# Attention scores from stacked f32r parts, two heads in two halves of the array, three banks for transposed tiles

### What is the reference?

```python
x  = L0_attn_x                                  # (4, 1024, 256)
xn = layernorm(x)
# attention: 16 heads of 16 columns, rotary embedding on q and k
q, k, v = rope(split(xn @ Wq + bq)), rope(split(xn @ Wk + bk)), split(xn @ Wv + bv)
w       = softmax(einsum('bhnd,bhmd->bhnm', q, k) / sqrt(256), axis=-1)
attn    = merge(einsum('bhnm,bhmd->bhnd', w, v)) @ Wo + bo
# experts: each of 8 takes its 1024 best tokens of 4096
scores  = softmax(xn @ Wr); G, idx = top_k(scores.T, 1024)
ffn     = zeros.at[idx].add(G * (gelu(xn[idx] @ W1 + b1) @ W2 + b2))
out     = x + attn + ffn
```

### What does the change do?

- q and k are split into two f32r parts, not three bf16 ones, and the products of the scores are three terms of 16 rows (48), not six (96). The maxima are two more rows, not three.
- Two of the four heads of a group stand in partitions 0 to 63 and two in 64 to 127, and the order of heads alternates between them. A unit issues one transposed tile, two pairs of a transposed tile and half a score tile, the weighted sum, one more such pair, and half a score tile.
- Transposed tiles rotate through three PSUM banks, not two; the weighted sum has one bank, not two, and its transposes go through a slot among the score tiles.
- 24 score tiles come ahead of the first unit, not 16, and the first group's other 8 run two to a unit.
- Loads of a group's parts are issued in four pieces, and constants (ones, tables of the routing) are made during the first stage.

```diff
@@ -43,9 +43,13 @@
 QT = S // P
 HALF = S // 2
 VW = 32
-TERMS = ((0, 0), (0, 1), (1, 0), (0, 2), (2, 0), (1, 1))
+TERMS = ((0, 0), (0, 1), (1, 0))
 SROWS = DH * len(TERMS)
-MROWS = 3
+MROWS = 2
+HP = 2
+ROWS = P // HP
+HEAD_OF = (2, 0, 3, 1)
+T_ORDER = (2, 0, 1, 3)
...
-        self.qst = sb("qst", [P, 2, 2, HG, HALF], BF16)
-        self.kst = sb("kst", [P, 2, HG, 2, HALF], BF16)
+        self.qst = sb("qst", [P, 2, 2, HG // HP, HALF], F32R)
+        self.kst = sb("kst", [P, 2, HG // HP, 2, HALF], F32R)
...
-    LOADS = 3 * len(TERMS)
-
-    def load(self, sp, b, hg, par, which=range(LOADS)):
-        heads = slice(hg * HG, (hg + 1) * HG)
+    PIECE = HP * len(TERMS)
+    EARLY = 3 * PIECE
+    Q0, K0, K1, Q1 = range(PIECE), range(PIECE, 2 * PIECE), range(2 * PIECE, 3 * PIECE), range(3 * PIECE, 4 * PIECE)
...
             pool.wait_ge(s_pool, 3)
             pool.tensor_copy(keep.tail[:, :, E], tid_i[:, :]).then_inc(s_const, 1)
             pool.tensor_copy(e_f[:, :], e_i[:, :]).then_inc(s_const, 1)
+            def fill(hp):
+                pool.memset(stacks.kst[hp * ROWS + ROWS // 2:(hp + 1) * ROWS, :, :, :, :].bitcast(F32), 1.0).then_inc(s_ones, 1)
+
+            pool.wait_ge(s_const, 2)
+            fill(0)
+            pool.wait_ge(s_ones, 1)
+            pool.memset(stacks.values[:, :, :, :, DH], 1.0).then_inc(s_one, 1)
...
 
             dve.wait_ge(s_w, 16 * NW)
+            dve.tensor_reduce(member[:, :], keep.ident[:, :].rearrange("p (c e) -> p e c", e=E), AX_X, ALU.add)                .then_inc(s_group, 1)
...
 
             def remainder(t, r, w):
                 dve.wait_ge(s_q1, t * 2 + (w + 1))
-                if not (isinstance(t, int) and t == 0):
-                    dve.wait_ge(s_q3, t * 2 + (w - 1))
-                dve.tensor_tensor(rest[:, w, :], qr[:, r % 2, w, :], parts[:, r % 2, w, 0, :], ALU.subtract).then_inc(s_r1, 1)
-
-            def third(t, r, w):
-                dve.wait_ge(s_q2, t * 2 + (w + 1))
-                dve.tensor_tensor(parts[:, r % 2, w, 2, :], rest[:, w, :], parts[:, r % 2, w, 1, :],
-                                  ALU.subtract).then_inc(s_q3, 1)
+                dve.tensor_tensor(parts[:, r % 2, w, 1, :], qr[:, r % 2, w, :], parts[:, r % 2, w, 0, :].bitcast(F32),
+                                  ALU.subtract).then_inc(s_q2, 1)
 
             def pairs(b, first):
...
     FIRST_TILES = QT * HG // 2
-    LATE = FIRST_TILES // LAG
+    PRELUDE = QT * HG - 2 * LAG
     TURN_A, TURN_B = 12, 4
+    SLOTS = QT * HG + 2
+    M_AFTER = {(TURN_B + 1) * HG + HG - 1: 1, (TURN_A + 1) * HG + HG - 1: 0}
+    ITEMS = [item for n in range(UNITS * HG) for item in ([("max", M_AFTER[n])] if n in M_AFTER else []) + [("tile", n)]]
+    BANK = {item: n % 3 for n, item in enumerate(ITEMS)}
+
+    def bank_free(eng, g, item, last):
+
+        n = ITEMS.index(item) - 3
+        if last and ITEMS[n] == ("max", 0) and n > 0:
+            n -= 3
+        turn = g - 1 if n < 0 else g
+        if isinstance(turn, int) and turn < 0:
+            return
+        kind, what = ITEMS[n]
+        if kind == "tile":
+            eng.wait_ge(exp_done, turn * (UNITS * HG) + (what + 1))
+        else:
+            eng.wait_ge(mrow_ready, turn * 2 + (2 if what == 1 else 3))
+
+    FIRST_BANK = TB + 2
+
+    def slot_of(s):
+
+        return s + (1 if s >= FIRST_TILES else 0)
+
+    def turn_slot(half):
+        return FIRST_TILES if half == 0 else SLOTS - 1
...
-                n = HG * QT // 2
+                n = HG // HP * QT // 2
                 for part in range(MROWS):
-                    sp.dma_start(qst[SROWS + part:SROWS + part + 1, par, half, :, :].rearrange("o j (q t) -> o (j q) t", t=P),
-                                 mrow[part * n:(part + 1) * n, half, :]).then_inc(mrow_in[half], 16)
+                    for hp in range(HP):
+                        row, at = hp * ROWS + SROWS + part, (part * HP + hp) * n
+                        sp.dma_start(qst[row:row + 1, par, half, :, :].bitcast(F32).rearrange("o j (q t) -> o (j q) t", t=P),
+                                     mrow[at:at + n, half, :].bitcast(F32)).then_inc(mrow_in[half], 16)
...
             def group(b, r):
                 g, par = b * 4 + r, r % 2
+                nb, nh = b + (r + 2) // 4, (r + 2) % 4
+                put_max(g, par, 1)
+                sp.wait_ge(st_ready, g * (UNITS * HG) + QT * HG)
+                stacks.load(sp, nb, nh, par, stacks.Q0)
+                sp.wait_ge(st_ready, g * (UNITS * HG) + (QT + QT // 2) * HG)
+                stacks.load(sp, nb, nh, par, stacks.K0)
                 put_max(g + 1, 1 - par, 0)
-
                 sp.wait_ge(st_ready, g * (UNITS * HG) + UNITS * HG)
-                stacks.load(sp, b + (r + 2) // 4, (r + 2) % 4, par)
-                put_max(g + 1, 1 - par, 1)
+                stacks.load(sp, nb, nh, par, stacks.K1)
+                stacks.load(sp, nb, nh, par, stacks.Q1)
                 sp.wait_ge(pv_done, g * UNITS + UNITS)
                 stacks.load_values(sp, bass.ds(g + 2, 1), par)
...
-                    pe.matmul(ps[:, TB + j % 2, :], kst[0:SROWS + MROWS, par, j, kt // 4, kt % 4 * P:(kt % 4 + 1) * P],
-                              qst[0:SROWS + MROWS, par, half, j, :],
+                for n, j in enumerate(T_ORDER):
+                    if n == 0 and u % QT == 0:
+
+                        pe.wait_ge(mrow_in[half], g * (16 * MROWS * HP) + 16 * MROWS * HP)
+
+                    bank_free(pe, g, ("tile", u * HG + n), last)
+                    rows = slice(j // HP * ROWS, j // HP * ROWS + SROWS + MROWS)
+                    pe.matmul(ps[:, TB + BANK[("tile", u * HG + n)], :], kst[rows, par, j % HP, kt // 4, kt % 4 * P:(kt % 4 + 1) * P],
+                              qst[rows, par, half, j % HP, :],
                               start=True, stop=True).then_inc(st_ready, 1)
                     yield
...
-                qt, j = s // HG, s % HG
-                n = g * (QT * HG) + s
+                qt, j = s // HG, HEAD_OF[s % HG]
+                rows = slice(j // HP * ROWS, j // HP * ROWS + SROWS)
+                n = g * SLOTS + slot_of(s)
                 if not (isinstance(g, int) and n < 2):
                     pe.wait_ge(max_done, n - 1)
                 for half in range(2):
-                    last = pe.matmul(ps[:, SB + 2 * (s % 2) + half, :], qst[0:SROWS, par, qt // 4, j, qt % 4 * P:(qt % 4 + 1) * P],
-                                     kst[0:SROWS, par, j, half, :], start=True, stop=True)
-                last.then_inc(s_ready, 1)
+                    last = pe.matmul(ps[:, SB + 2 * (slot_of(s) % 2) + half, :], qst[rows, par, qt // 4, j % HP, qt % 4 * P:(qt % 4 + 1) * P],
+                                     kst[rows, par, j % HP, half, :], start=True, stop=True)
+                    if half == 1:
+                        last.then_inc(s_ready, 1)
+                    yield
...
-                if kt == 0:
-
-                    pe.wait_ge(mrow_ready, g * 2 + (half + 1))
+                if kt == 0 and not (isinstance(g, int) and g == 0 and half == 0):
+
+                    pe.wait_ge(o_copied, g * 2 + half)
                 pe.wait_ge(exp_done, g * (UNITS * HG) + (u + 1) * HG)
                 for j in range(HG):
-                    last = pe.matmul(ps[VW * j:VW * j + DH + 1, OB + half, :], vgr[:, par, kt, j, :],
+                    last = pe.matmul(ps[VW * j:VW * j + DH + 1, OB, :], vgr[:, par, kt, j, :],
...
-            for s in range(FIRST_TILES):
-                scores(0, 0, s)
-            turn_max(0, 0)
-            for _ in scores_t(0, 0, 0, 0):
+            for s in range(PRELUDE):
+                if s == FIRST_TILES:
+                    pe.wait_ge(in_late[0], 16 * NLATE)
+                if s == FIRST_TILES + 1:
+                    turn_max(0, 0, FIRST_BANK)
+                for _ in scores(0, 0, s):
+                    pass
+            for _ in scores_t(0, 0, 0, False):
                 pass
 
...
+                    halves = [tile for of in tiles for tile in [scores(*of)] * 2]
+
+                    def step(n):
+                        for tile in halves[n * len(halves) // 4:(n + 1) * len(halves) // 4]:
+                            next(tile)
+
                     next(ahead, None)
-                    for tile in tiles:
-                        scores(*tile)
+                    if u == TURN_B and not first:
+                        turn_outputs(g, 1, False)
+                    if u == TURN_A:
+                        turn_outputs(g + 1, 0, last)
                     next(ahead, None)
+                    step(0)
                     next(ahead, None)
+                    step(1)
                     outputs(g, par, turns, u)
-                    for _ in ahead:
-                        pass
-                    if u == 2 and not first:
-                        turn_outputs(g - 1, 1)
...
-                    if u == QT + 2:
-                        turn_outputs(g, 0)
```

(114 more changed lines are left out.)

150 lines of the change are left out of this document (64 added, 86 removed).

### What does the profiler show before the change?

How to read it: one execution, slowest core, us unless ns; L and a number is a source line. 1 busy time by engine, 2 the same in 40 slices (tenths; PEclk the granted TensorE clock), 3 DMA queues, 4 the chain that set the end, 5 groups by cost and what they waited for, 6 DMA issues and landing times. The chain is left out here.

```text
span 1489.8 us, 24488 instructions
## 1 busy us (share of the span) xinstructions
PE 1324.6 (89%) x7302; PEld 689.2 (46%) x7302; DVE 1102.0 (74%) x1619; ACT 779.5 (52%) x1335; POOL 502.3 (34%) x473
## 2 busy tenths in 40 slices
PE   5765636899999999999999999998789999999997
PEld 4543411222222222223222322222469889998897
DVE  6879996688888888888788888883366765577663
ACT  3613221477777777777777777777342342323320
POOL 2320006757666666600000000000244435444353
PEclk9878655899999999999999999999999999999999
DMA  5322356142454235421333133300562444434522
GB/s 171 113 39 93 106 138 110 33 73 58 68 82 73 63 61 86 73 35 23 50 43 42 16 50 50 42 9 1 165 217 45 104 111 92 88 73 102 114 29 29
DMA packets 109192, 110.69 MB, mean 74 GB/s; under 512 B 24017, under 2 KB 95452, under 8 KB 109152
## 3 DMA queue, kind: packets, MB, share of 16 engines
q1 hardware_dynamic: 86064, 88.53, 27.6%
q0 software_dynamic: 23088, 21.66, 8.9%
HBM read 67.00 MB, written 64.24 MB: 88 GB/s over the span
## 5 line engine op out<-in xcount | busy, mean ns | idle before, releaser
L1069 DVE TENSOR_REDUCE mx<-psum 128x1 f32<-128x1024 f32 x512 | 602.4, 1219 | 128.9 <-PE psum L931 127.6
L1043 ACT ACTIVATE pt<-psum 128x512 f32<-128x512 f32 x1024 | 568.0, 596 | 222.5 <-PE psum L919 217.9
L919 PE MATMUL psum<-qst,kst 99*128 99x512 bf16 x1024 | 338.0, 388 | 32.9 <-ACT pt L1043 20.0
L931 PE MATMUL psum<-kst,qst 96*128 96x512 bf16 x1024 | 277.0, 389 | 10.7 <-DVE mx L1069 6.8
L889 POOL DMA_INDIRECT slot_rows<-stage,where x256 | 250.6, 979 | 101.6 <-issue 68.8
L944 PE MATMUL psum<-pt,vgr 128*17 128x512 f32 x2048 | 272.9, 605 | 0.7 <-ACT pt L1043 0.7
L919 PEld LDWEIGHTS psum<-qst,kst 99*128 99x128 bf16 x1024 | 86.1, 97 | 382.4 <-ACT pt L1043 331.3
L1252 POOL COPY turn<-heads 128x256 f32 (+1 forms) x32 | 17.4, 551 | 444.6 <-PEq L1333 423.6
L931 PEld LDWEIGHTS psum<-kst,qst 96*128 96x128 bf16 x1024 | 97.0, 98 | 140.1 <-DVE mx L1069 35.3
L1376 PE MATMUL psum<-w_high,h_high 128*128 128x256 f32 x512 | 145.0, 283 | 0.0
L1376 PE MATMUL psum<-w_high,h_low 128*128 128x256 f32 x512 | 144.2, 282 | 0.0
(11 more groups left out here) (143 smaller groups left out, 1332.7 us busy)
## 6 DMA issues: line engine op xcount, KB each, us to landing
w<-in_W SPq DMA_DIRECT2D x16, 1024.0 KB, 6.9
qst<-q_parts SPq DMA_DIRECT2D x192, 64.0 KB
kst<-k_parts SPq DMA_DIRECT2D x96, 128.0 KB
rows<-slot_rows SPq DMA_DIRECT2D x8, 1060.0 KB, 5.8
q_parts<-parts SPq DMA_DIRECT2D x16, 384.0 KB, 2.7
k_parts<-parts SPq DMA_DIRECT2D x16, 384.0 KB, 3.4
vgr<-values SPq DMA_DIRECT2D x16, 272.0 KB, 2.4
stage<-xrow POOLq DMA_DIRECT2D x32, 132.5 KB, 2.5
```

What stands on the lines that cost most here:

```text
L919: pe.matmul(ps[:, TB + j % 2, :], kst[0:SROWS + MROWS, par, j, kt // 4, kt % 4 * P:(kt % 4 + 1) * P], qst[0:SROWS + MROWS, par, half, j, : ...
L931: last = pe.matmul(ps[:, SB + 2 * (s % 2) + half, :], qst[0:SROWS, par, qt // 4, j, qt % 4 * P:(qt % 4 + 1) * P], kst[0:SROWS, par, j, hal ...
L1043: act.activation(pt[:, u % 2, j, :], ps[:, TB + j % 2, :], ACT.Exp, scale=SCALE).then_inc(exp_done, 1)
L1069: dve.tensor_reduce(mx[:, qt // 4, j, qt % 4:qt % 4 + 1], ps[:, SB + 2 * (s % 2):SB + 2 * (s % 2) + 2, :] .rearrange("p b n -> p (b n)"), ...
```

### How long did it take before?

| | |
|---|---|
| median of 3 runs | 1486.57 us |
| the profiled execution: its own time, its span | 1491.41 us, 1489.8 us |
| PE busy, span | 1324.6 us (89%) |
| VectorE busy, span | 1102.0 us (74%) |
| ScalarE busy, span | 779.5 us (52%) |
| GpSimd busy, span | 502.3 us (34%) |

### What happened to the run time?

The edit saved 6.3% of the run time.

The changed kernel took 1392.21 us (median of 4 runs, 1387.29 to 1397.44) against 1486.44 us: a ratio of 0.9365, 95% interval 0.932 to 0.941. Two of its runs lie near 1387.5 us and two near 1397 us; the profiled one is of the first kind, 1387.85 us with a span of 1385.9 us.

A forecast was written before the change was run, and what follows sets the result against it. TensorE was taken to bound attention before the change, VectorE after it. From 1486.6 us it took 81 (15 groups), 22 (rotary stage) and 8 (constants and score tiles in front): 1376 us, between 1342 and 1430 us 8 times in 10.

The forecast's parts named there:

- TensorE bounds attention, and the pairs take that bound away: Attention: TensorE, busy 193.9 of 200 us, bounds; paired score matmuls save 11 us a group, so it would need 36.5 us.
- VectorE then bounds at 40 us a group, and waits among the three engines make it 43.5 us: Attention: row maxima keep VectorE at 40.2 us a group; with waits 43.5 us, saving 5.4 us in each of 15 groups.
- The rotary stage loses 22 us: Rotary stage, before attention: VectorE bounds it, and its 32 third-part subtractions, 22.0 us, go, saving 22 us.
- Constants made earlier give 4 us: Before attention: making constants earlier saves perhaps 4 us.
- More score tiles in front give 4 us: Start of attention: eight more score tiles in front cover the wait for first maxima, perhaps 4 us; the tiles only move.
- The full clock might be lost in attention, because TensorE is no longer always busy: Attention, strongest way to the other side: at half clock a group needs 73 us; five such groups give about 1523 us.
- the time without concurrency: Whole kernel if the two matmuls of a pair did not stream at once: near 1455 us, still faster.

### Why was the prediction right or wrong?

Forecast were 1376 us, in a range of 1342 to 1430; measured 1392.21 us. The number came out well, but neither of the two limits that the prediction named set the pace of attention. **The main cause of the gain is a shorter loop from one weighted sum to the next, 2.61 us instead of 2.87 us in each ordinary unit: a third PSUM bank takes one of two exponentials out of it, and two matmuls that stream at once in the two halves of TensorE's array keep its last link short.** The links, in us, each from the timeline of an ordinary unit:

| link | before | changed | pairs undone alone | two banks alone |
|---|---|---|---|---|
| weighted sum to the next transposed tile | 0.98 | 0.99 | 0.98 | 0.98 |
| that tile to its exponential | 0.43 | 0.53 | 0.53 | 0.53 |
| through the exponentials to the tile that waits for the bank | 1.14 (two) | 0.65 (one) | 0.65 (one) | 1.14 (two) |
| that tile to the next weighted sum | 0.32 | 0.44 | 0.67 | 0.43 |
| unit | 2.87 | 2.61 | 2.83 | 3.08 |

Either is needed: a middle group of four heads took 49.0 us before and 44.5 us with both. With only the pairs undone (the order of heads changed so that a transposed tile and the half score tile behind it use the same half of the array) it took 48.7 us, hardly less than before the change; with only the third bank taken away 51.4 us, and the kernel 1509.56 us. The 14 middle groups carry 63.9 of the 103.9 us between the profiled runs.

- *TensorE bounds attention, and the pairs take that bound away.* This step failed, if narrowly. TensorE was busy for 193.9 of 200 us, but late in the last group, with half of its score matmuls and all of VectorE's maxima gone, the unit was still 2.88 us: the loop with two banks set it, and in the middle groups it made TensorE wait for only some 0.05 us a unit. So the pairs had to come with the third bank; with two banks the unit was 3.08 us, longer than before. What the pairs did is right as far as it goes: matmuls of a pair start within 0.01 us of each other, and without them the last link of the loop is 0.23 us longer. There are four pairs in a unit, and not three with two single matmuls as the forecast had it, and one matmul behind another in the same half comes 0.23 us later, where the bf16 ones before stood 0.22 us apart. The Trainium skill, "TensorEngine Tiling (Array Packing)", section PSUM Bottleneck, says that tiling speeds up TensorE but not the emptying of PSUM, which may become the limit; the trace agrees, with the 0.43 us in each unit that a weight load waits for an exponential to free a bank.
- *VectorE then bounds at 40 us a group, and waits among the three engines make it 43.5 us.* This step failed. The loop sets the ordinary unit at 2.61 us, while VectorE's maxima take 2.35 us of it. With the maxima taken over half of the keys, VectorE's busy time in 200 us fell by 69 us but a group only by 1.0 us; with one of four exponentials halved, a group fell by 2.7 us and the kernel to 1340.9 us. That the number came out close (43.5 forecast, 44.5 measured, 4.6 us saved a group instead of 5.4) is luck: an allowance for waits stood in it that no row had sized.
- *The third bank.* The prediction gave it no term. It is worth 6.9 us a group where the pairs are there: with two banks the kernel took 1509.56 us, 22 us more than before the change, some of it from a lower clock in the last group.
- *The rotary stage loses 22 us.* Right in mechanism, too large in size: from its first instruction to the end of its last subtraction it went from 129.7 to 114.7 us, 15 us less. The forecast took the busy time of the 32 subtractions, 22.0 us; the instruction behind one starts 0.60 us after it, so they fill about 19 us of the chain. And without them VectorE idles more in the search for thresholds that runs in between: in most rounds 0.15 us in front of the first of two candidates, which had no gap before, and 6.3 us in all instead of 4.0.
- *Constants made earlier give 4 us.* Right: the rotary stage starts at 84.26 instead of 88.86 us.
- *More score tiles in front give 4 us.* Right in direction, too small. From the first score matmul to the end of the first group it took 81.7 instead of 95.9 us, 14.2 us less, of which 4.6 us are what every group gained. Before, the first three units, with four score tiles each, took 7.23 us at a clock of 0.74 on the mean, TensorE waiting in turn for maxima. After the change the first two, with two score tiles each, took 4.04 us at 0.50, and ahead of the units a score tile costs 1.27 us at the same clock. So the move of eight tiles was no mere move.
- *The third stage.* The forecast had no term for it. From the last group's copy of outputs to the end it took 4.8 us less, 3.1 of them ahead of the experts' first matmul; the cause is open.
- *The full clock might be lost in attention, because TensorE is no longer always busy.* It was not, in the changed kernel: 1.00 from 254 us to the end of attention. Nor was it in the middle groups with two banks, where TensorE was busy for only 173 of 200 us. There the two kernels without pairs lost it, with TensorE busy for 198 of 200 us: for 3 and 17 us with three banks, throughout with two. High busy time alone is not the reason either, for with the pairs in place and one exponential halved TensorE was busy for 197.7 of 200 us at 1.00. And the time without concurrency, forecast as 1455 us, was 1458.49 us at best and up to 1502.42 us, with a granted clock of 0.950 in the shortest run and 0.910 in the longest.

Open: why two of four runs of the changed kernel took some 10 us longer. Their mean granted clock was 0.940 and 0.943, against 0.947 and 0.951, which would fit a later return of the full clock in the first group; but none of them was profiled.

### What carries over to other kernels?

An engine that is busy for 97% of a stretch need not be what sets its pace, and when a change takes it off its limit, the next busiest engine need not be the new one. Walk the loop of one iteration (matmul, wait for the result, the engine that empties the bank, the matmul that wants the bank) and add its links from the timeline, in the kernel before as well. If that sum exceeds the busiest engine's work, the number of buffers sets the pace: here halving one exponential of four, a link of the loop, gained 2.7 us a group, and taking 69 of 178 us from VectorE gained 1.0 us. Test it with one bank less and with one link shortened, and look for a stretch that lacks part of the work, as the last group did: if its iterations are as long, that part did not count.

### What did the runs show of the hardware?

- Two f32r matmuls of 48 or 50 rows in the two halves of the array start together, last 0.50 us when they follow a gap and 0.39 us behind others, and the pair behind comes 0.34 us later and the next 0.24 us; behind each other in one half they stand 0.23 us apart.
- The clock does not follow the busy time of the profile. With neither pairs nor third bank TensorE was busy for 198 of 200 us and held 0.50 of its clock through all of attention, 2176.91 us in all. With the pairs undone alone and the same busy time it ran at 1.00 in the middle and 0.70 late. With the pairs in place it held 1.00 through the middle groups in every profiled run, whether TensorE was busy for 173 (two banks), 188 (the changed kernel) or 197.7 of 200 us (one exponential halved). The Trainium skill, "TensorE: Matmul & The Clock Gate", section Part 1: The HAM clock gate, says that the throttled state is the default and that activity releases it; by that rule and the busy time, the kernel with neither should have been released, and was not. Why the kernels without pairs lose the clock is open; even in them two of a unit's eight score matmuls still start within 0.03 us of each other.
